# Folded key-value weights, shorter linear layers and new instruction orders in an eight-core hybrid block

**Profile.** How to read it: one execution, slowest core, us unless ns; L and a number is a source line. 1 busy time by engine, 2 the same in 40 slices (tenths; PEclk the granted TensorE clock), 3 DMA queues, 4 the chain that set the end, 5 groups by cost and what they waited for, 6 DMA issues and landing times.

```text
span 297.9 us, 4441 instructions; the slowest of 8 cores (292.5 to 297.9 us)
## 1 busy us (share of the span) xinstructions
PE 255.9 (86%) x1553; PEld 201.6 (68%) x1553; DVE 235.0 (79%) x365; ACT 189.8 (64%) x433; POOL 210.2 (71%) x120
## 2 busy tenths in 40 slices
...
GB/s 140 236 17 141 2 77 59 77 108 76 101 94 54 109 105 71 73 0 1 0 2 0 2 1 0 2 0 3 0 0 0 0 2 0 2 0 3 0 36 36
DMA packets 7814, 12.14 MB, mean 41 GB/s; under 512 B 934, under 2 KB 3110, under 8 KB 7664
## 3 DMA queue, kind: packets, MB, share of 16 engines
...
...
## 4 chain that ended last, share of the span: by engine, by line
PE 33%; ACT 22%; DVE 19%; POOL 13%; issue 7%; DMA 3%; SPq 1%; DVEq 0%; POOLq 0%; ACTq 0%
PE bank L1234 22%; DVE hs L825 7%; PE bank L1238 7%; ACT d_a L1100 5%; ACT b_u L1118 4%; POOL q_arena L553 3%; POOL weighed L654 3%; DMA rows<-in_rows 3%; ACT q_arena L1015 2%; POOL q_arena L541 2%; PE bank L1368 2%; DVE q_arena L940 1%; DVE q_stats L738 1%; PE bank L1242 1%; POOL q_rstd L610 1%
## 5 line engine op out<-in xcount | busy, mean ns | idle before, releaser
L654 POOL TENSOR_TENSOR weighed<-hs,c_sb 128x1024 f32<-128x1024 f32 x32 | 75.8, 2378 | 15.2 <-DVE hs L825 9.5
L825 DVE TENSOR_TENSOR_SCAN hs<-d_a,bank 128x1024 f32<-128x1024 f32 x32 | 72.5, 2281 | 7.5 <-PE bank L1368 3.7
L1234 PEld LDWEIGHTS bank<-late,q_arena 128*128 128x128 f32 x388 | 49.8, 204 | 8.9 <-ACT q_arena L1210 3.0
L1234 PE MATMUL bank<-late,q_arena 128*128 128x128 f32 (+1 forms) x388 | 52.0, 288 | 3.4 <-ACT q_arena L1210 1.6
L1100 ACT ACTIVATE d_a<-q_arena,middle 128x511 f32<-128x511 f32 x64 | 42.1, 711 | 6.5 <-DVE hs L825 6.5
L1238 PE MATMUL bank<-early,weighed 128*128 128x128 f32 x256 | 40.1, 312 | 5.6 <-POOL weighed L654 5.5
L1238 PEld LDWEIGHTS bank<-early,weighed 128*128 128x128 f32 x256 | 34.1, 158 | 11.0 <-POOL weighed L654 10.1
L1238 PE MATMUL bank<-early,q_arena 128*128 128x128 f32 x288 | 37.5, 289 | 2.6 <-ACT q_arena L1179 1.9
L1238 PEld LDWEIGHTS bank<-early,q_arena 128*128 128x128 f32 x288 | 34.9, 149 | 4.3 <-issue 3.4
L1118 ACT ACTIVATE b_u<-q_arena 128x256 f32<-128x256 f32 x80 | 33.4, 494 | 0.0
L558 POOL TENSOR_TENSOR q_arena<-q_arena 128x2048 f32<-128x2048 f32 x7 | 28.5, 4078 | 5.0 <-ACT q_arena L1183 5.0
...
## 6 DMA issues: line engine op xcount, KB each, us to landing
...
```

Source lines behind the costliest of these rows:

```text
L654: pool.tensor_tensor(weighed[:, k % 2, :, :], hs[:, k % 2, :, :], c_sb[:, k % C_SLOTS, None, :].broadcast_to([P, HALVES, TOK]), ALU.mult) \
L825: dve.tensor_tensor_scan(hs[:, k % 2, :, :].rearrange("p h t -> p (h t)"), d_a[:, k % 2, :, :].rearrange("p h t -> p (h t)"), input_of(g). ...
L1234: return pe.matmul(out, lhsT, rhs, start=start, stop=stop)
```

**Timings so far.**

| | before |
|---|---|
| time, median of 3 runs | 299.04 us (298.81 to 302.13) |
| profiled execution, time | 299.64 us |
| profiled execution, span of the slowest core | 297.9 us |
| spans of the 8 cores | 292.5 to 297.9 us |
| TensorE matmul, busy | 255.9 us (86%) |
| VectorE, busy | 235.0 us (79%) |
| GpSimd, busy | 210.2 us (71%) |
| ScalarE, busy | 189.8 us (64%) |
| chain that ended last, by engine | PE 33%, ACT 22%, DVE 19%, POOL 13%, issue 7%, DMA 3% |

**Computes.**

```python
x = x + mamba(layernorm(x))        # depthwise conv over 4 steps, 16 states, scan over 512 tokens
x = x + ffn(layernorm(x))          # per token: 16 x 16 softmax attention over heads, then 8 gated experts
x = x + linear(layernorm(x))       # linear attention
x = x + ffn(layernorm(x))
# in ffn:
h = rmsnorm(x, gamma1)
q = h @ Wq + bq
kv = (h @ Wdown + bdown) @ Wup + bup          # 128 -> 64 -> 256, no function in between
x1 = x + softmax_over_heads(q k / sqrt(8)) v @ Wo + bo
y = x1 + sum_e gate_e * (rmsnorm(x1, gamma2) @ We[e])
# in linear:
q = elu(x @ Wq + bq) + 1
k = elu(x @ Wk + bk) + 1
k = k / sqrt(sum_over_8(k * k) + 1e-6)
y = layernorm(x + (q k^T) v @ Wo + bo) * gamma + beta
```

**Patch.** The down and up projections of the feed-forward layer are multiplied together once (`fold_w`, `fold_b`; the bias in three bf16 parts by `fold_hi`, `fold`, `fold_mid`, `fold_low`), into the tile that held the convolution's weights. Keys and values are then each one product with the scaled input plus a bias product of 96 rows per tile, and the step `lat` is gone. In the linear layer elu + 1 is computed as max(x + 1, min(exp(x), 1)), with the one added in the bias row; its reciprocal root has two Newton steps with adjusted constants in place of three; small sums and the centred output lie in PSUM; the residual is added from the turned tile. The small products of the step width and of the rows run over 128 rows, filled with zeros. All four plans are new: among other moves `m0.nrm` goes to ScalarE and `m1.nrm` to VectorE, `m0.rows_mid` goes from the start to the second sequence's scans, and in the last layer GpSimd adds 10 expert pieces in place of 7, while ScalarE gates 12 of 16 in place of 8. The diff, cut to its core:

```diff
-m0.rstd m1.rstd m0.pick m1.taps:0 m0.w:0 m0.w:1 m0.w:2 m1.taps:1 m0.w:3 m0.w:4 m0.w:5 m0.w:6 m0.w:7 m0.w:8 m0.w:9
...
-c0.qk:3 c0.pv:0 l1.out_rstd c1.rstd c1.rstd_ln c0.pv:1 c1.qk:2 c1.qk:3 c0.rstd2 c1.pv:0 c1.pv:1 c1.pv:3 c0.xx1
-c0.share:3 c0.share:5 c1.rstd2 c1.xx1 c1.share:0 c1.share:1 c1.share:3 c1.share:5 c1.share:6
+m0.rstd m0.pick m1.rstd m1.taps:0 m0.w:0 m1.taps:1 m0.w:1 m0.w:2 m0.w:3 m0.w:4 m0.w:5 m0.w:6 m0.w:7 m0.w:8 m0.w:9
...
+c0.rstd_ln l1.out_rstd c1.rstd c1.rstd_ln c0.pv:3 c1.qk:1 c1.qk:2 c0.rstd2 c1.pv:0 c1.pv:1 c1.pv:3 c0.xx1 c0.share:0
+c0.share:3 c0.share:4 c0.share:5 c1.rstd2 c0.share:6 c1.xx1 c1.share:0 c1.share:1 c1.share:3 c1.share:4 c1.share:5
...
-m0.norm m0.nrm m0.taps m0.weights m1.norm m0.taps1 m0.rows m0.bc m0.u:0 m0.bc_low m0.u:1 m0.rows_low m0.bx:0 m0.scan:0
...
+m0.norm m0.taps m1.norm m1.nrm m0.taps1 m0.weights m0.rows m0.bc m0.bc_low m0.u:0 m0.u:1 m0.bx:0 m0.scan:0 m0.bx:1
...
-m0.nT m0.tap m0.rows_hi m0.rates m0.conv:0 m0.conv:1 m0.z:0 m0.z:1 m1.nrm m0.bc m0.dt_low m0.rows_mid m0.soft:0
...
+m0.nrm m0.nT m0.tap m0.rows_hi m0.rates m0.conv:0 m1.nT m0.z:0 m0.conv:1 m1.tap:0 m0.bc m0.dt_low m0.z:1 m0.soft:0
...
+        w_kv = conv_in_w.rearrange("p (n d) -> p n d", n=4)
...
-        conv_row = dt_w[96:97, HALVES * P:2 * HALVES * P]
-        tap_row = dt_w[96:97, 2 * HALVES * P:]
...
+        conv_row = dt_w[:, HALVES * P:2 * HALVES * P]
+        tap_row = dt_w[:, 2 * HALVES * P:]
...
+        def of_heads(s, n):
+
+            return bank[:, s.extra, n * TILES * H:(n + 1) * TILES * H]
...
-            sp.dma_start(dt_w[96:96 + RANK + 1, :], dt_w_d).then_inc(s_dt_w.sem, 16)
+            sp.dma_start(dt_w[96:P, :], dt_w_d).then_inc(s_dt_w.sem, 16)
...
-                dve.memset(s.dt_lo[96:P, :], 1.0)
-                dve.memset(s.latT[LAT:LAT + 1, :], 1.0)
+                dve.memset(s.dt_lo[:, :], 1.0)
+            dve.memset(dt_w[0:96, :], 0.0)
...
+                if step == "fold":
+
+                    dve.wait_ge(s_rows_vector.sem, s_rows_vector.at("low"))
+                    dve.wait_ge(s_fold_scalar.sem, s_fold_scalar.at("hi"))
+                    dve.scalar_tensor_tensor(rows_rest[:, 0:4 * D], kv_parts[:, :], minus_rest[:, 0:1], bank[0:96, s.high, :],
+                                             ALU.mult, ALU.add).then_inc(s_fold_vector.sem, 1)
+                if step == "fold_low":
+                    dve.wait_ge(s_fold_scalar.sem, s_fold_scalar.at("mid"))
+                    dve.tensor_tensor(kv_parts[64:96, :], rows_rest[64:96, 0:4 * D], kv_parts[64:96, :], ALU.subtract) \
+                        .then_inc(s_fold_vector.sem, 1)
...
-                    dve.scalar_tensor_tensor(s.k_tok[:, :, :], by_tile(high), 0.0, s.k_exp[:, :, :],
-                                             ALU.max, ALU.add).then_inc(s.l_vector.sem, 1)
+                    dve.scalar_tensor_tensor(s.k_tok[:, :, :], s.k_exp[:, :, :], 1.0, by_tile(high),
+                                             ALU.min, ALU.max).then_inc(s.l_vector.sem, 1)
...
+                    sums, moved = of_heads(s, 0), of_heads(s, 1)
                     dve.wait_ge(s.l_scalar.sem, s.l_scalar.at("k_squared"))
                     link(dve, s.steps, dve.tensor_reduce(
-                        s.k_ss, s.k_sq.rearrange("p c (h e) -> p (c h) e", e=HD), AX.X, ALU.add))
-                    link(dve, s.steps, dve.tensor_scalar(s.k_ss, s.k_ss, RMS_EPS, None, ALU.add))
-                    link(dve, s.steps, dve.tensor_scalar(s.k_y.bitcast(I32), s.k_ss.bitcast(I32), -0.5,
+                        sums, s.k_sq.rearrange("p c (h e) -> p (c h) e", e=HD), AX.X, ALU.add))
+                    link(dve, s.steps, dve.tensor_scalar(sums, sums, RMS_EPS, None, ALU.add))
+                    link(dve, s.steps, dve.tensor_scalar(s.k_y.bitcast(I32), sums.bitcast(I32), -0.5,
                                                          float(0x5F3759DF), ALU.mult, ALU.add))
-                    for n in range(3):
+                    for n, gain in enumerate(RSQRT_GAINS):
                         if n:
                             dve.wait_ge(s.steps.sem, s.noted["k_rstd"])
-                        link(dve, s.steps, dve.tensor_tensor(s.k_a, s.k_y, s.k_y, ALU.mult))
-                        link(dve, s.steps, dve.scalar_tensor_tensor(s.k_a, s.k_a, -0.5, s.k_ss, ALU.mult, ALU.mult))
-                        s.noted["k_rstd"] = note(s.steps, dve.scalar_tensor_tensor(s.k_y, s.k_a, 1.5, s.k_y, ALU.add, ALU.mult))
+                        link(dve, s.steps, dve.tensor_tensor(moved, sums, s.k_y, ALU.mult))
+                        link(dve, s.steps, dve.scalar_tensor_tensor(moved, moved, -0.5 * gain, s.k_y, ALU.mult, ALU.mult))
+                        s.noted["k_rstd"] = note(s.steps, dve.scalar_tensor_tensor(s.k_y, moved, 1.5 * gain, s.k_y,
+                                                                                   ALU.add, ALU.mult))
...
-                        ins = dve.scalar_tensor_tensor(s.lin[:, c, :], bank[:, low, c * D:(c + 1) * D], s.mv[:, c, 0:1],
+                        ins = dve.scalar_tensor_tensor(by_tile(low)[:, c, :], by_tile(low)[:, c, :], s.mv[:, c, 0:1],
...
+                if step == "fold_w":
+
+                    act.wait_ge(s_fold.sem, s_fold.at("w"))
+                    act.activation(conv_in_w[:, :], bank[:, s.high, :], ACT.Copy).then_inc(s_fold_scalar.sem, 1)
+                if step == "fold_hi":
+                    act.wait_ge(s_fold.sem, s_fold.at("b"))
+                    act.activation(kv_parts[:, :], bank[0:96, s.high, :], ACT.Copy).then_inc(s_fold_scalar.sem, 1)
+                if step == "fold_mid":
+                    act.wait_ge(s_fold_vector.sem, s_fold_vector.at("rest"))
+                    act.activation(kv_parts[:, :], rows_rest[:, 0:4 * D], ACT.Copy).then_inc(s_fold_scalar.sem, 1)
...
-                    link(act, s.scalar_steps, act.activation(s.k_exp[:, :, :], by_tile(s.high), ACT.Relu, scale=-1.0))
-                    act.activation(s.k_exp[:, :, :], s.k_exp[:, :, :], ACT.Exp, scale=-1.0) \
+                    act.activation(s.k_exp[:, :, :], by_tile(s.high), ACT.Exp, bias=minus_one[:, :]) \
...
-                if step == "lat":
-                    act.wait_ge(s["lat_projected"].sem, s["lat_projected"].at(p))
-                    act.activation(s.latT[0:LAT, :], bank[0:LAT, high, :], ACT.Identity, bias=f_bdown[:, 0:1]) \
-                        .then_inc(s["lat_ready"].sem, 1)
...
+            def by_folded(b, lhsT, kinds):
+
+                for c, n in enumerate(kinds):
+                    mm(bank[:, b, D * c:D * c + D], ones[:, 0:P], kv_parts[:, D * n:D * n + D], c == 0, False)
+                for c, n in enumerate(kinds):
+                    ins = mm(bank[:, b, D * c:D * c + D], lhsT[:, P * c:P * c + P], w_kv[:, n, :], False, c == TILES - 1)
+                return ins
...
-                    mm(bank[:, low + h, :], dt_w[96:96 + RANK + 1, P * h:P * h + P], s.dt_lo[96:96 + RANK + 1, :]) \
+                    mm(bank[:, low + h, :], dt_w[:, P * h:P * h + P], s.dt_lo[:, :]) \
...
+                    pe.wait_ge(s_late.sem, 3 * 16)
+                    pe.wait_ge(s_ytc.sem, s_ytc.at(b))
+                    mm(bank[:, high, :], w_up["down"][0:LAT, :], up[0:LAT, 0:4 * D]).then_inc(s_fold.sem, 1)
+                if step == "fold_b":
+                    pe.wait_ge(s_fold_scalar.sem, s_fold_scalar.at("w"))
+                    mm(bank[0:96, high, :], w_up["down_bias"], up[:, 0:4 * D]).then_inc(s_fold.sem, 1)
...
-                    mm(bank[:, low, :], ident, s.l_nrm[:, :, :], False, False)
+                    for c in range(TILES):
+                        add_turned(bank[:, low, P * c:P * (c + 1)], s.l_nT[:, P * c:P * (c + 1)], False, False)
...
-                    pe.wait_ge(s["lat_ready"].sem, s["lat_ready"].at(p))
-                    for c in range(TILES):
-                        ins = mm(bank[:, high, D * c:D * c + D], s.latT[:, P * c:P * c + P],
-                                 up_w[:, 2 if by_vector(VECTOR_SCORE, b, p, c) else 0, :])
-                    ins.then_inc(s["k_projected"].sem, 1)
+                    pe.wait_ge(s["hT_ready"].sem, s["hT_ready"].at(p))
+                    pe.wait_ge(s_fold_vector.sem, s_fold_vector.at("low"))
+                    by_folded(high, s.hT, [2 if by_vector(VECTOR_SCORE, b, p, c) else 0 for c in range(TILES)]) \
+                        .then_inc(s["k_projected"].sem, 1)
...
+        for name in PLUS_ONE:
+            rows[1, slice(*columns(pack)[0][name])] = 1.0
```

More of the change, by code:

```diff
@@ new lines @@
+m1.w:7 m1.w:8 m1.w:9 a0.rstd_ln m1.w:10 m1.w:11 m1.w:12 m1.w:13 m1.w:14 m1.w:15 a0.qk:2 a0.qk:3 a0.pv:0 a1.rstd
+a1.rstd_ln a0.pv:3 a1.qk:0 a1.qk:1 a0.rstd2 a1.pv:0 a0.xx1 a0.share:1 a0.share:3 a1.pv:1 a1.pv:2 l0.rstd a1.xx1 l0.xb
+a1.rstd2 a1.share:0 l0.out_rstd a1.share:1 a1.share:2 c0.rstd a1.share:4 l1.rstd c0.qk:0 c0.qk:2 c0.qk:3 l1.xb
+c0.rstd_ln l1.out_rstd c1.rstd c1.rstd_ln c0.pv:3 c1.qk:1 c1.qk:2 c0.rstd2 c1.pv:0 c1.pv:1 c1.pv:3 c0.xx1 c0.share:0
```

(77 more changed lines are left out.)

70 lines of the change are left out of this document (31 added, 39 removed).

**Forecast.** No engine was taken to bound the span, but a chain of waits changing engines. Terms 2.0 + 3.0 + 1.3 + 1.8 - 1.4 = 6.7 us, cut to three quarters, 5 us, gave 294.0 us, range 287.0 to 300.5 us.

**Effect.** The edit saved 5.5% of the run time.

| | before | after |
|---|---|---|
| time, median of 4 runs each | 300.59 us (298.81 to 302.43) | 282.59 us (281.91 to 282.82) |
| profiled execution, time | 299.64 us | 282.82 us |
| profiled execution, span of the slowest core | 297.9 us | 281.0 us |
| spans of the 8 cores | 292.5 to 297.9 us | 278.4 to 281.0 us |
| TensorE matmul, busy | 255.9 us | 231.9 us |

The ratio is 0.945, with a 95% interval of 0.942 to 0.948; 294.0 us was forecast, with a range from 287.0 us.

A forecast was written before the change was run, and what follows sets the result against it.

The forecast's parts named there:

- The Relus and the Newton step: Second linear layer, all chain: loses a Relu of about 0.6 us and one Newton step of three 0.24 us operations, 1.3 us.
- The dropped step `lat`: Feed-forward layer: each use loses a 0.68 us copy and 0.85 us product; two of four uses on the chain, 3.0 us.
- the folding: Scans, where VectorE is nearly full: two added VectorE operations like the one of 0.69 us, 1.4 us lost.
- The start: Sequence 1's normalization (1.53 us) and bias rows' middle part (0.95 us) leave ScalarE's way to the first scan, 2.0 us gained.
- Three expert pieces fewer on TensorE at the end: Last layer: TensorE, which ends the chain, adds three expert pieces fewer at 0.6 us each, 1.8 us gained.
- Three quarters of the sum: Whole kernel: savings often end in another wait, so of the summed 6.7 us only three quarters, 5 us, were counted.
- The rival: Scans: strict orders make VectorE or GpSimd wait, folding and ScalarE gating cost more than saved, 302 us; slower by over 2%: 0.08.

**Why the prediction was partly right and missed the size.**

The kernel takes 282.6 us, 0.945 of the time before. The main cause is the linear layer's placement and work, and within it the placement in PSUM. By the median span of the cores at a granted clock of 0.90 or more, the changed kernel takes 279.7 us and the kernel before 293.3 us; with the small sums of the key norm and the centred output put back in SBUF alone it is 289.4 us, and with all of the linear layer's operations of before 293.4 us. The prediction was faster by 5 us to 294.0 us, the right way, and its range ended at 287.0 us.

- **The placement in PSUM.** The sum had no term for it. That is the step that failed. VectorE's small steps with all operands in SBUF waited for GpSimd's large instructions that were under way. With the sums in SBUF three steps of 128x64 took 0.77, 3.59 and 1.21 us and ended each with a GpSimd instruction; with an operand in PSUM they took 0.23 us each. The trace of before already had the sign: a step of 64 elements that took 1.95 us inside a GpSimd product of 3.67 us, in the same chain of waits from which the prediction took the 0.24 us of the Newton steps beside it. The Trainium skill, page "SBUF — State Buffer", section "SBUF: two separate sides", says that VectorE and GpSimd share one pair of ports, that a VectorE instruction in a two-port mode or with two SBUF inputs needs it, and that "the other fully blocks" until the first is done. By that rule the three steps end with GpSimd's instructions, and the trace agrees to 0.07 us.
- **What a wait costs.** The sum had no term for TensorE's clock either. 4.9 us of such waiting in sequence 1 became 7.3 us up to the layer's output: TensorE stood idle for 5.21 us behind it, its granted clock went from 1.00 to 0.50, its level of 1.2 GHz, and the products behind took 1.8 times as long (2.07 in place of 1.16 us). The kernel before had the same: on core 0 a small step of 3.35 us, TensorE idle for 4.11 us, and the same products in 2.07 us. The Trainium skill, page "TensorE: Matmul & The Clock Gate", section "What's actually happening", says that "activity releases the throttle"; the clock of 0.50 after the idle time agrees.
- **The Relus and the Newton step, counted at 1.3 us.** The term was mis-sized: with Relu, a third Newton step and the residual's product put back alone, the cores took 284.1 us, so these are worth 4.4 us. The prediction counted one Relu in one sequence; there are two in each, and it had no price for the residual's product. These three were not taken apart.
- **The dropped step `lat` (a copy and a 64-row product), 3.0 us, and the folding, 1.4 us lost.** Right in kind, but small: undoing the folding cost 3.6 us net, where the two terms made 1.6 us. The 0.85 us taken for the product is the mean of one record, and the trace shows each such product as two records, 1.07 us together at a granted clock of 1.00.
- **The start, 2.0 us gained.** Wrong: the pieces left ScalarE's way, and others took their place. On core 0 the first scan started at 28.2 us in place of 27.6; on four other cores it started 1.6 to 2.2 us earlier than before, but over the eight cores the last scan started at 125.3 to 127.5 us where before had 125.5 to 128.0 us, so some 0.5 us of it was left.
- **Three expert pieces fewer on TensorE at the end, 1.8 us.** Wrong: from the linear output of sequence 1 to the end core 0 took 55.9 us before and 55.5 us after. The three pieces are all sequence 0's. In sequence 1, which ends last, TensorE adds three pieces and GpSimd five in both kernels, and TensorE's three take 2.74 us in both. Before, the two engines ended within 0.03 us of each other; after, GpSimd ended 0.3 us behind TensorE. So fewer pieces on TensorE alone could not shorten the end.
- **The wide products.** Not priced at all. With 9 rows in place of 128 the cores took 284.3 us, 4.6 us more. The products are as long as before; what differs is TensorE's granted clock, 0.86 in place of 0.96 from 60 to 90 us over the eight cores.
- **Three quarters of the sum.** The cut was the wrong way: the gain was more than the whole sum of 6.7 us. Here one wait less also kept TensorE's clock.
- **The rival.** It said that the strict new orders open waits, for 302 us. With the old operations they do: the kernel before in the new orders stood at 301.1 us, 7.8 us slower. Part of that is the linear layer: the new orders put three GpSimd products in a row beside VectorE's small steps, and the three steps took 0.77, 3.58 and 1.22 us there too. With the new operations the same orders are worth 8.0 us. Neither half shows what the other is worth: new operations in the old orders gained 5.6 us.

What stays open: which of the many moves in the orders bring the 8.0 us, since no run moved them singly, how the Relus, the third Newton step and the residual's product share their 4.4 us, and how the step from 9 to 128 rows acts on the clock; the runs show that it does, not by what rule.
